# Two graph layers on one core: order of the loads, and a mask widened by casting transfers

### What does this kernel compute?

```python
def _gat_head(h, node_adj, edge_adj, W, a):
    hW = h @ W
    hp = (node_adj > 0).astype(hW.dtype) @ hW
    hm = (node_adj < 0).astype(hW.dtype) @ hW
    e_plus = leaky_relu(concatenate([hp, hm], axis=1) @ a, 0.2)[:, 0]
    att = where(edge_adj > 0, e_plus[None, :], NEG_INF)      # e_minus where it is below 0
    att = softmax(att, axis=1)
    return att * edge_adj @ hW

def _gru_cell(x, hstate, Wih, Whh, bih, bhh):
    gi, gh = x @ Wih.T + bih, hstate @ Whh.T + bhh
    ir, iz, inn = split(gi, 3, axis=1)
    hr, hz, hn = split(gh, 3, axis=1)
    r, z = sigmoid(ir + hr), sigmoid(iz + hz)
    n = tanh(inn + r * hn)
    return (1.0 - z) * n + z * hstate

h = maximum(layernorm(x1), 0.0)                              # x1: x after the first layer
edge_output = _gru_cell((adj - diag) @ h, h, ...)
node_output = _gru_cell(sum(_gat_head(h, ...) for 3 heads) / 3, h, ...)
out = x1 + de[:, None] * edge_output + dn[:, None] * node_output
```

### Which lines change?

Five edits. SyncE sends all loads of turned rows before it stores and reloads the first row factors. In a GRU step the hidden state's load goes ahead of the residual's. The mask is widened by casting transfers of GpSimd's queue from FP8 to BF16, one for each unit, started when the unit two before has been multiplied; the columns keep their order, so the row factors and the stores lose their even and odd parts, and ScalarE takes 6 of a unit's 12 biased maxima, no longer 8. Tiles 2 and 3 of the last column group are written to `y`, which is free then. Twelve of the row sums run ahead of the heads' products.

```diff
-            JA = (3, 3, 2)
+            JA = (2, 2, 2)
-                m16 = sb("m16c", [P, 2, JG, CW], U16, f_scope)
+                m16 = sb("m16c", [P, 2, JG, CW], BF16, f_scope)
+            def result(c, it):
+                return y[:, 1, it, :] if c == C - 1 and it >= 2 else att[:, it % 2, :]
...
                 def store(c):
                     for it in range(Q):
                         sp.wait_ge(att_ready, c * Q + it + 1)
-                        for par in range(2):
-                            rows_of = att_i[c * Q + it, par, :, :]
-                            sp.dma_start(rows_of, att[par * HP:(par + 1) * HP, it % 2, :]).then_inc(stored[it % 2], 16)
+                        sp.dma_start(att_d[:, c * Q + it, :], result(c, it))\
+                            .then_inc(stored[it % 2], 16)
...
-                for q in range(2, 7):
+                for q in range(2, NG):
                     sp.wait_ge(wh_done, Q * (q - 1))
                     nodes(q)
                 keep_rows(0)
                 rows(0)
-                for q in range(7, NG):
-                    sp.wait_ge(wh_done, Q * (q - 1))
-                    nodes(q)
                 keep_rows(1)
...
                     support(q)
-                    sp.wait_ge(y_ready, q - 1)
-                    residual(q)
                     sp.wait_ge(i_done, 2 * (q - 1))
                     sp.wait_ge(sum_ready, q - 1)
                     hidden(q)
+                    sp.wait_ge(y_ready, q - 1)
+                    residual(q)
...
             @block.gpsimd
             def _(pool):
-                pool.wait_ge(m_done, 2 * 2 * G2)
+                def widen(n):
+                    c, r = divmod(n, G2)
+                    if n == 1:
+                        pool.wait_ge(wh_done, T)
+                    if n >= 2:
+                        pool.wait_ge(u_done, (n - 1) * H)
+                    pool.dma_start(m16[:, n % 2, :, :], mask[:, r * JG:(r + 1) * JG, c * CW:(c + 1) * CW])\
+                        .then_inc(m_in[n % 2], 16)
+
+                widen(0)
+                for n in range(1, NU):
+                    widen(n)
...
-                    v.tensor_scalar(rt.rearrange("p (t a q) -> p t q a", a=2, q=HP),
-                                    rsi.rearrange("p (t q a) -> p t q a", a=2, q=HP),
-                                    -256.0, 256.0 * 255, ALU.mult, ALU.add).then_inc(rows_ready, 1)
+                    v.tensor_scalar(rt, rsi, -2048.0, 2048.0 * 255, ALU.mult, ALU.add).then_inc(rows_ready, 1)
...
                 def unit(n):
-                    v.wait_ge(m_done, 2 * n + 2)
+                    v.wait_ge(m_in[n % 2], 16 * (n // 2 + 1))
+                    if n == 0:
+                        v.wait_ge(lo_ready, T)
...
-                        if k == 0 and n + 1 < NU:
-                            widen(n + 1)
...
                 pe.wait_ge(pw_ready, 1)
+                for j in range(12):
+                    exponents(0, j)
                 for j in range(T):
-                    if j < T // 2:
-                        exponents(0, 2 * j)
-                        exponents(0, 2 * j + 1)
+                    if j < (T - 12) // 2:
+                        exponents(0, 12 + 2 * j)
+                        exponents(0, 13 + 2 * j)
                     mixed(j)
```

More of the change, by code:

```diff
@@ L22 @@
 F32, F16, BF16 = mybir.dt.float32, mybir.dt.float16, mybir.dt.bfloat16
-I16, I32, U8, U16 = mybir.dt.int16, mybir.dt.int32, mybir.dt.uint8, mybir.dt.uint16
+I16, I32, U8 = mybir.dt.int16, mybir.dt.int32, mybir.dt.uint8
 F8 = mybir.dt.float8e4
@@ L70, in graph_layers @@
     att_d = nc.dram_tensor("att_d", (N, F), F32).ap().rearrange("(t p) f -> p t f", p=P)
-    att_i = att_d.rearrange("p t f -> t p f").rearrange("t (q a) f -> t a q f", a=2)
     r_d = nc.dram_tensor("r_d", (N,), F32).ap()
@@ L717, in graph_layers @@
             HF1 = H * F1
-            JA = (3, 3, 2)
+            JA = (2, 2, 2)
             AS, VS = sum(JA), H * JG - sum(JA)
-            HP = P // 2
             G = 4
@@ L777, in graph_layers @@
             stored = [sem("g_stored0"), sem("g_stored1")]
-            m_done, u_done = sem("g_mask"), sem("g_u_done")
+            m_in, u_done = [sem("g_mask_in0"), sem("g_mask_in1")], sem("g_u_done")
             va_done, vd_done = sem("g_weights_act"), sem("g_weights_dve")
@@ L814, in store @@
                         sp.wait_ge(att_ready, c * Q + it + 1)
-                        for par in range(2):
-                            rows_of = att_i[c * Q + it, par, :, :]
-                            sp.dma_start(rows_of, att[par * HP:(par + 1) * HP, it % 2, :]).then_inc(stored[it % 2], 16)
+                        sp.dma_start(att_d[:, c * Q + it, :], result(c, it))\
+                            .then_inc(stored[it % 2], 16)
                 def features(q):
-                    sp.wait_ge(stored[0], 64 * (q + 1))
-                    sp.wait_ge(stored[1], 64 * (q + 1))
+                    sp.wait_ge(stored[0], 32 * (q + 1))
+                    sp.wait_ge(stored[1], 32 * (q + 1))
                     sp.dma_start(ag[q % 2], att_d[:, q * Q:(q + 1) * Q, :]).then_inc(a_in[q % 2], 16)
@@ L852, in _ @@
                     if c == 2:
-                        sp.wait_ge(m_done, 2 * 2 * G2)
+                        for k in range(2):
+                            sp.wait_ge(m_in[k], 16 * G2)
                         for q in range(2):
@@ L982, in _ @@
                         row_factors(0)
[L984 to L995, removed]
                 def unit(n):
@@ L1033, in drain @@
                             one = rden[:, it, k:k + 1]
-                            to = att[:, it % 2, :]
+                            to = result(c, it)
                             if k == 0:
-                                if 2 * c + it // 2:
-                                    v.wait_ge(stored[it % 2], 32 * (2 * c + it // 2))
+                                if 0 < 2 * c + it // 2 < 2 * C - 1:
+                                    v.wait_ge(stored[it % 2], 16 * (2 * c + it // 2))
                                 v.tensor_scalar(to, a[:, it, k, 0:F], one, None, ALU.mult).then_inc(summed, 1)
@@ L1042, in drain @@
                                     .then_inc(summed if k < H - 1 else att_ready, 1)
-                widen(0)
                 for n in range(NU):
@@ L1084, in finish @@
                     v.wait_ge(y_turned, q + 1)
+                    if q == 1:
+                        v.wait_ge(stored[0], 32 * C)
+                        v.wait_ge(stored[1], 32 * C)
                     if q >= 2:
```

### What did one profiled run look like?

The page is one execution under the profiler, slowest core; times in us unless marked ns, Lnnn a source line. Parts: engine busy times, 40 slices in busy tenths (PEclk is TensorE's granted clock), DMA queues, the critical chain, the costliest instruction groups (busy, mean ns, idle before and its releaser), DMA issues.

```text
span 965.3 us, 21922 instructions
## 1 busy us (share of the span) xinstructions
PE 888.1 (92%) x9497; PEld 732.2 (76%) x9497; DVE 711.9 (74%) x1273; ACT 598.7 (62%) x867; POOL 53.0 (5%) x79
## 2 busy tenths in 40 slices
PE   3799999999999999795999999999999999888775
PEld 3799999999954455334898999999999999744332
DVE  6677898989950000277799999999999999665565
ACT  3666687787830001265678989888888888533231
POOL 1622221000000000000000100000000000000000
PEclk9899999999999999797999999999999999999998
DMA  8799999960202113110001010501000000021321
GB/s 158 67 129 104 105 116 129 113 105 2 66 25 43 44 55 109 66 53 29 2 19 30 2 30 3 145 6 30 4 27 7 24 7 8 11 78 55 109 75 34
DMA packets 93808, 53.64 MB, mean 56 GB/s; under 512 B 8792, under 2 KB 89232, under 8 KB 93712
## 3 DMA queue, kind: packets, MB, share of 16 engines
q0 software_dynamic: 33920, 16.79, 21.1%
q1 hardware_dynamic: 59792, 35.46, 13.1%
HBM read 89.94 MB, written 12.62 MB: 106 GB/s over the span
## 4 chain that ended last, share of the span: by engine, by line
DVE 34%; PE 19%; issue 4%; DMA 1%; ACT 0%; SPq 0%; DVEq 0%
DVE uw L1009 19%; PE gbanks L1158 6%; DVE uw L1018 6%; PE gbanks L1177 3%; PE gbanks L1178 3%; DVE m16c L995 2%; DVE m16c L993 2%; PE gbanks L1125 2%; PE gbanks L1109 2%; DVE att L1041 2%; PE gbanks L1191 1%; PE gbanks L1194 1%; DVE att L1038 1%; DVE xh L964 1%; DMA m16c<-h1t_d 0%
## 5 line engine op out<-in xcount | busy, mean ns | idle before, releaser
L1158 PE MATMUL gbanks<-xh,uw 128*128 128x129 f16 x6144 | 370.4, 221 | 12.5 <-ACT uw L912 12.5
L1158 PEld LDWEIGHTS gbanks<-xh,uw 128*128 128x128 bf16 x6144 | 359.2, 98 | 25.1 <-ACT uw L912 13.8
L912 ACT ACTIVATE uw<-uw,kb 128x512 int16<-128x512 bf16 x512 | 327.6, 711 | 58.0 <-DVE uw L1009 46.3
L1009 DVE TENSOR_TENSOR uw<-m16c,nrow 128x2048 bf16<-128x2048 uint16 x192 | 234.5, 1222 | 10.0 <-PE gbanks L1158 9.1
L664 PE MATMUL banks<-hx,w 128*128 128x129 f32 x2048 | 230.6, 276 | 2.7 <-DVE w L556 2.7
L664 PEld LDWEIGHTS banks<-hx,w 128*128 128x128 f32 x2048 | 230.4, 193 | 3.0 <-issue 3.0
L556 DVE SCALAR_TENSOR_TENSOR w<-rel,scal,mask 128x1024 f32<-128x1024 f32 x128 | 163.1, 1281 | 28.9 <-PE banks L664 18.4
L355 ACT ACTIVATE rel<-rrow,scal 128x1024 f32<-128x1024 f32 x96 | 116.9, 1235 | 28.0 <-DVE w L556 28.0
L671 PE MATMUL banks<-mask,h 128*128 128x512 fp8e4 x512 | 112.8, 383 | 0.0
L671 PEld LDWEIGHTS banks<-mask,h 128*128 128x128 f16 x512 | 50.5, 99 | 60.8 <-issue 2.3
L1018 DVE TENSOR_SCALAR uw<-uw,kb 128x512 int16<-128x512 bf16 x256 | 84.6, 352 | 4.5
(11 more groups left out here) (147 smaller groups left out, 555.8 us busy)
## 6 DMA issues: line engine op xcount, KB each, us to landing
mask<-in_adj_t POOLq DMA_DIRECT2D x64, 256.0 KB, 39.5
nrow<-row_d SPq DMA_DIRECT2D x8, 384.0 KB, 3.7
xs<-in_x SPq DMA_DIRECT2D x8, 256.0 KB, 5.4
xg<-in_x SPq DMA_DIRECT2D x4, 512.0 KB, 6.8
x_d<-xg SPq DMA_DIRECT2D x4, 512.0 KB, 7.2
xg<-h_d SPq DMA_DIRECT2D x8, 256.0 KB, 3.5
sup_d<-st SPq DMA_DIRECT2D x8, 256.0 KB, 2.0
h1t_d<-h1t SPq DMA_DIRECT2D x8, 256.0 KB, 2.1
```

Source lines behind the costliest of these rows:

```text
L912: act.activation(uw[:, k, jt, :].bitcast(I16), uw[:, k, jt, :], ACT.Relu, bias=kb[:, k, j:j + 1]).then_inc(va_done, 1)
L1009: v.tensor_tensor(uw[:, k, :, :].rearrange("p j (t i) -> p j t i", i=P), m16[:, n % 2, :, :].rearrange("p j (t i) -> p j t i", i=P), nrow[ ...
L1158: last = pe.matmul(acc[c % 2][:, it, k * F1:(k + 1) * F1], uw[:, k, jt, it * P:(it + 1) * P], xh[:, k, j, part, :], start=j == 0 and k == ...
```

### How fast was the old version?

| what | value |
|---|---|
| time, median of three runs | 961.54 us (960.78 to 964.69) |
| the profiled execution: its own time, its span | 967.0 us, 965.3 us |
| busy share of PE, PEld, DVE, ACT, POOL | 92%, 76%, 74%, 62%, 5% |
| chain that ended last, by engine | DVE 34%, PE 19%, issue 4% |
| 600 to 700 us (heads' stage): PE and DVE busy | 97.90 and 98.34 us of 100 |
| 900 to 965 us (GRU steps): PE and DVE busy, granted clock | 46.49 and 37.72 us of 65, 0.91 |
| one GRU step: first product, last product's end, next step's first product | 896.76, 908.2, 911.23 us |
| hidden state's load for that next step goes out at | 907.80 us |
| row factors' reload goes out at; typical landing in that stage | 436.43 us; 3.5 us |
| casting loads by GpSimd's queue at the start (64 of 256 KB), issue to landing | 5.9 us shortest, 39.5 us median |
| four bias loads by GpSimd's queue in the heads' stage | 2.5 us median |

### Faster or slower?

Change in run time: -4.3%.

| what | before | after |
|---|---|---|
| time, median of four runs | 962.09 us (960.78 to 964.69) | 921.95 us (920.03 to 926.65) |
| ratio, 95% interval | | 0.9573 (0.9539 to 0.9607) |
| the profiled execution: its own time, its span | 967.0 us, 965.3 us | 920.8 us, 919.0 us |
| first load of turned rows to VectorE's first multiplication of the heads' stage | 50.35 us | 40.01 us |
| heads' stage, from there to the end of VectorE's last multiplication | 382.66 us | 381.18 us |

The three stages differ by 10.3, 1.5 and 31.0 us, 42.9 us in all. The two spans differ by 46.3 us; the other 3.4 us lie ahead of the first of these stages, in the first layer, so they are scatter between two executions: the eight kernels whose traces are used here begin that stage between 393.8 and 397.9 us, those with and without the change mixed. The medians differ by 40.1 us.

What follows compares the result with a forecast made beforehand. The prediction took different things to bound three stages, VectorE in the heads' stage, and summed 961.5 - 6.5 - 2.5 - 3 - 17 = 932.5 us, with 1 or 2 more possible from fewer clock dips; it predicted 932 us, between 922 and 950.

Steps and rivals of the forecast that it cites:

- The GRU steps: TensorE's six waits at step starts, 19.2 us, go; steps fall from 14.5 towards 11.5 us; 17 us counted.
- clock dips: In the GRU steps, fewer clock dips after TensorE's waits may give 1 or 2 us more.
- VectorE's chain: In a GRU step, VectorE's chain is as long as TensorE's 11.5 us of work, so 17 us were counted.
- The stage ahead of the heads: Last turned rows' load sent earlier ends TensorE's 6.64 us wait; first VectorE product moves from 448.3 to 441.5: 6.5 us gained.
- only moves TensorE work about: Ahead of the heads, putting twelve row sums first only moves TensorE work about; no gain counted.
- the row factors' reload: Ahead of the heads, this reload, landing near 440, ends last, so the first VectorE product comes about 441.5.
- The heads' stage: VectorE is the limit; widening goes, two maxima per unit come from ScalarE: 0.04 us a unit, about 2.5 us in all.
- The last tiles of the heads' result: Behind the heads' stage, the last four tiles no longer wait for stores: 3.1 us, 3 in the sum.
- The strongest way to the other side: Heads' stage: widening transfers take 9 us, stage grows some 62 us, time near 995 us; slower by over 0.5% given 0.09.

Runs made afterwards that it cites:

- A second kernel with the stage as after: The kernel after with tiles 2 and 3 of the last column group written to the two shared buffers again: 923.93 us, ratio 0.9565 to the kernel before.

### Why was the prediction right in kind and too small in size?

The main cause of the measured 40.1 us is the order of two loads on SyncE's queue in the GRU steps. The hidden state's load stood behind a residual load that had to wait for a buffer, so every step from the third on began with TensorE idle. With the two loads exchanged alone the old kernel took 939.3 us against 963.7 us: 24.4 us.

- **The GRU steps: 17 us were forecast for TensorE's six waits, and 1 or 2 more for clock dips behind them.** The mechanism was right: the six waits of 19.2 us together are gone. The size is the step that failed. The prediction took one step's 14.5 us for all of them, to fall towards 11.5 us. The six steps took 91.05 us, 15.2 each, since the mean granted clock was only 0.9 in two of them, and they fell to 11.18 each, 24.0 us in all; the last step, begun after a wait too, gave 1.8 us more. Filling the waits with extra matmuls, with the load as late as ever, brought the steps to 14.5 us on average and the last from 22.8 to 21.1 us: the clock's part is 5.8 us, where 1 or 2 had been allowed. So 25.8 us stand where 18 to 19 were forecast. VectorE's chain, which the prediction held to be as long as TensorE's 11.5 us, did not bound the step either: after, TensorE is busy for the whole 11.18 us and VectorE for 9.1.
- **The stage ahead of the heads: 6.5 us were forecast for sending the last load of turned rows (the `h` that the heads' products read) earlier, and nothing for putting twelve row sums first.** The stage gained 10.3 us. The load's order was sized well: with that load put back late, the stage took 45.9 us in place of 40.0, 5.9 us more. That putting the sums first "only moves TensorE work about" was wrong: with the sums put back between the products the stage took 43.3 us, 3.3 more, since TensorE then waited 1.75 us for the heads' weights and did its first products slowly (1.65 us in place of 0.91, at a granted clock of 0.70 in place of 0.80 in the first 12 us). A second kernel with the stage as after took 40.7 us, so these figures are good to some 0.7 us. The rest came with the natural order of columns: VectorE's instruction that writes the row factors fell from 1.36 to 0.43 us, and VectorE no longer widens a mask ahead of its first multiplication; a kernel with VectorE widening again, which has both back, took 1.5 us longer for the stage. The prediction also had the row factors' reload end last, near 440 us; after, VectorE's last subtractions for the heads' products end at 434.42 and its first multiplication begins at 434.51.
- **The heads' stage: 2.5 us were forecast for taking the widening from VectorE, and 1.5 us were gained.** This was read rightly and came out a little smaller: VectorE's time for one unit of the stage (four row tiles of one column group) fell from 5.38 to 5.35 us, because what the widening gave free the two maxima moved from ScalarE took again. With VectorE widening once more the stage took 0.8 us longer (four kernels that widen so took 382.0 to 383.5 us for it, four with the transfers 380.6 to 381.5), and the whole kernel 925.05 us, a ratio of 0.9592 to the kernel before where the change gave 0.9573, no difference that the times show.
- **The last tiles of the heads' result: 3 us were forecast for VectorE's wait of 3.1 us for their stores.** The first GRU step fell from 15.9 to 10.9 us, 5.0 us: 3.2 us of TensorE's wait, and 1.8 us of its work, which had been slower behind that wait (12.73 us busy at a mean granted clock of 0.89, then 10.90 at 1.00). The reason was only half right: with the last two tiles written to the buffers of the two before them again and whole stores kept, the step took 12.5 us, so their free buffer alone is worth 1.6 us. The rest is most likely that tiles are now stored whole and no longer in halves, which no run shows alone.
- **The strongest way to the other side, casting transfers that come late at 9 us each, did not come about.** They landed in 3.3 us (median), 7.7 us at most, and VectorE waited 1.9 us for them in the whole heads' stage.

The terms measure 10.3, 1.5, 5.0 and 25.8 us in the trace where 6.5, 2.5, 3 and 18 to 19 were forecast. So the time ended at 921.95 us, just under the stated range of 922 to 950 us. The three terms that came out too small have one form: a wait of TensorE was priced by its length, or not at all, without the slow products behind it.

The Trainium skill, "TensorE: Matmul & The Clock Gate", section on HAM oscillation, describes matmul groups that wait for a transfer, fall back to the lower clock and begin every next group slowly. The trace agrees in part: of the six steps behind waits of 3.1 to 3.6 us, two ran at a mean of 0.89 and 0.90 of the full clock and a third, the last, began slowly (its first two pairs of products took 1.94 and 1.91 us in place of 1.02), while the other three ran at 1.00; with the waits filled, all steps between the first and the last ran at 1.00.

The Trainium skill, "SBUF — State Buffer", section "SBUF: two separate sides", says that transfers issued by GpSimd can starve while VectorE runs an instruction that holds the port both share. No run here shows that at a cost worth the name: with VectorE busy 311.5 of 320 us, the transfers' median landing was 3.3 us and VectorE's wait for them 1.9 us in all.

### What carries over to other kernels?

A queue that issues loads in program order passes one load's wait on to all behind it, as SyncE's did here for 24.4 us: put the load that is needed first, and whose buffer is free first, ahead of those that wait longer. Price a wait of TensorE by the whole step, not by its idle time alone: compare several steps, since some also run behind it at a lower clock. Work taken from the busiest engine only counts net of what is moved there in its place.

### What did the hardware show that was not expected?

- TensorE's granted clock fell after some waits of 3.06 to 3.59 us (3.06, 3.09 and 3.59) and not after others of the same length (3.10, 3.12 and 3.30 us, each followed by a step at 1.00). In the kernel before that cost 1.7 to 1.9 us in each of the three steps it hit (16.41 and 16.23 us beside 14.47, and 22.84 beside 21.10 with the wait filled). Which waits are hit was not settled. Two first pairs of a step before, one not hit and one hit (timeline):

```profile
896.76 1.10 PE L1177 MATMUL gbanks<-mask 128*128 128x512 f32 x2 [3.30 <-issue]
...
942.46 1.94 PE L1177 MATMUL gbanks<-mask 128*128 128x512 f32 x2 [3.59 <-issue]
```

- A transfer that widens 256 KB of FP8 in SBUF to 512 KB of BF16 in SBUF, in rows of 512 elements, landed 3.3 us (median) after its issue, beside a VectorE that was busy 97% of the time.
